# Transposes of the preceding slot put ahead of the fills in slots with value products, in a fused transformer kernel

**Profiler page.** The page is one execution under the profiler, slowest core; times in us unless marked ns, Lnnn a source line. Parts: engine busy times, 40 slices in busy tenths (PEclk is TensorE's granted clock), DMA queues, the critical chain, the costliest instruction groups (busy, mean ns, idle before and its releaser), DMA issues.

```text
span 1104.1 us, 25838 instructions
## 1 busy us (share of the span) xinstructions
PE 1066.0 (97%) x9382; PEld 894.6 (81%) x9382; DVE 706.7 (64%) x1718; ACT 819.6 (74%) x2561; POOL 509.1 (46%) x553
## 2 busy tenths in 40 slices
PE   7999999999999999999999999999999999999998
PEld 6787888888788788888888888888877888788776
DVE  6877766666766376755767566765667666655553
ACT  5877877876786487877778777787788757777656
POOL 2445444544553354544445445454545444444434
PEclk8999999999999999999999999999999999999999
DMA  9301000000000000000000000000000000000000
GB/s 237 114 1 43 2 5 1 1 1 7 5 2 8 7 2 5 7 8 2 1 5 8 7 2 1 5 8 7 2 5 2 7 1 2 1 1 5 5 1 13
DMA packets 13556, 15.13 MB, mean 14 GB/s; under 512 B 3253, under 2 KB 11193, under 8 KB 13433
## 3 DMA queue, kind: packets, MB, share of 16 engines
q1 hardware_dynamic: 12776, 11.19, 4.0%
q10 hardware_dynamic: 656, 2.31, 0.7%
HBM read 12.18 MB, written 1.31 MB: 12 GB/s over the span
## 4 chain that ended last, share of the span: by engine, by line
PE 82%; ACT 6%; DVE 6%; issue 4%; DMA 1%; POOL 0%; SPq 0%; ACTq 0%; DVEq 0%
PE s_bank L1081 15%; PE t_bank L1097 13%; PE o_bank L1142 13%; PE pa L1033 11%; PE y_bank L1160 8%; PE pb L1033 6%; ACT prob L570 4%; PE pa L1041 3%; DVE nmax L751 2%; PE pb L1041 2%; PE pb L1232 2%; PE o_bank L1132 1%; DVE qk_lo L819 1%; PE pa L1244 1%; DMA val_buf<-in_w_rem 1%
## 5 line engine op out<-in xcount | busy, mean ns | idle before, releaser
L484 POOL TENSOR_TENSOR prob<-prob,rinv 128x512 f32<-128x512 f32 (+2 forms) x416 | 427.4, 1048 | 543.4 <-DVE rinv L759 543.4
L570 ACT ACTIVATE prob<-s_bank,nmax 128x256 f32<-128x256 f32 (+2 forms) x832 | 382.9, 473 | 189.6 <-DVE nmax L751 188.6
L751 DVE TENSOR_REDUCE nmax<-s_bank 128x2 f32<-128x512 f32 (+2 forms) x416 | 267.0, 683 | 110.7 <-PE s_bank L1081 109.4
L585 ACT ACTIVATE pT<-t_bank 128x512 f32<-128x512 f32 (+1 forms) x416 | 224.0, 600 | 29.0 <-PE t_bank L1097 27.6
L1097 PE MATMUL t_bank<-ident,prob 128*128 128x128 f32 (+2 forms) x1664 | 215.1, 272 | 1.0 <-POOL prob L484 1.0
L1097 PEld LDWEIGHTS t_bank<-ident,prob 128*128 128x128 f32 (+2 forms) x1664 | 185.3, 141 | 8.2 <-issue 3.2
L570 ACT ACTIVATION_READ_ACCUMULATOR prob<-s_bank,nmax 128x1 f32 (+1 forms) x832 | 169.0, 203 | 0.0
L1142 PE MATMUL o_bank<-pT,val_buf 128*64 128x256 f32 x1280 | 156.8, 386 | 1.5 <-ACT pT L585 1.5
L759 DVE RECIPROCAL rinv<-rsum 128x2 f32<-128x2 f32 (+1 forms) x416 | 64.0, 161 | 138.4 <-ACT prob L570 137.1
L819 DVE TENSOR_TENSOR qk_lo<-pa,qk_hi 128x512 fp32r<-128x512 f32 x148 | 102.2, 691 | 36.5 <-ACT qk_hi L597 35.6
L1142 PEld LDWEIGHTS o_bank<-pT,val_buf 128*64 128x64 f32 x1280 | 84.3, 136 | 50.7 <-ACT pT L585 4.0
(11 more groups left out here) (236 smaller groups left out, 1858.3 us busy)
## 6 DMA issues: line engine op xcount, KB each, us to landing
wo<-in_w_o SPq DMA_DIRECT2D x2, 800.0 KB, 13.7
xs<-in_x SPq DMA_DIRECT2D x8, 160.0 KB, 2.3
second_buf<-in_w_main ACTq DMA_DIRECT2D x2, 640.0 KB, 4.4
out<-o_sb SPq DMA_DIRECT2D x8, 160.0 KB, 1.9
second_buf<-in_w_ctx SPq DMA_DIRECT2D x1, 960.0 KB, 13.0
second_buf<-in_w_rem ACTq DMA_DIRECT2D x2, 480.0 KB, 5.6
ctx_in<-in_ctx SPq DMA_DIRECT2D x8, 96.0 KB, 2.1
wf<-in_w_f SPq DMA_DIRECT2D x1, 400.0 KB
```

The lines of the kernel that those rows point to most:

```text
L484: pool.tensor_tensor(p, p, r, ALU.mult).then_inc(sems["norm_ready"], 1)
L570: last = act.activation(prob[0:min(q, P), i % RING, t * k:t * k + k], s_bank[i % 2][0:min(q, P), t * TOK:t * TOK + k], ACT.Exp, bias=nmax[ ...
L585: act.activation(pT[:, i % RINGT, :, 0:width], src, ACT.Copy).then_inc(sems["pT_ready"], 1)
L751: dve.tensor_reduce(nmax[0:q, i % RINGT, :], s_bank[i % 2][0:q, :].rearrange("p (t k) -> p t k", t=2)[:, :, 0:k], AX.X, ALU.max, negate=Tr ...
```

**Old kernel.**

- time, median of 3 runs (lowest to highest): 1103.89 us (1103.1 to 1104.93)
- the profiled execution: its own time, and its span: 1106.0 us, 1104.1 us
- TensorE busy, and mean granted clock: 1066.0 us (97%), 0.994
- ScalarE busy: 819.6 us (74%)
- VectorE busy: 706.7 us (64%)
- GpSimd busy: 509.1 us (46%)
- chain that ended last, by engine: PE 82%, ACT 6%, DVE 6%, issue 4%

**Computes.**

```python
x = cross_attention(layer_norm(x, g1, be1), layer_norm(x, g1, be1), wq1, wk1, wv1, wo1, bo1) + x   # "self", 20 heads of 64
x = cross_attention(layer_norm(x, g2, be2), context, wq2, wk2, wv2, wo2, bo2) + x                  # "cross", 20 heads of 64
x = geglu_ff(layer_norm(x, g3, be3), w_ff1, b_ff1, w_ff2, b_ff2) + x                               # width 640
# second stage, 8 heads of 20; enc is the first 252 context rows, ca the last 4
hs = _mha(x @ Wq, enc @ Wk, enc @ Wv)                                                              # "enc"
ca_q1 = jnp.einsum('btc,th->bch', ca, Wq_ca)[:, indices, :]
ca_hs1 = _mha(ca_q1, x, x)                                                                         # "ca"
ca_hs2 = _mha(ca_hs1 @ Wq, ca @ Wk_ca, ca @ Wv_ca)
out = (hs + ca_hs2) @ Wout + b_out + x
# attention in each of them:
scores = q @ k.T * SCALE; attn = softmax(scores); out = attn @ v
```

**Modification.** In slots that hold value products, TensorE issues the transposes of slot i-1 directly behind the value products, before the fills. In the other slots the order stays as it was. No other engine's program is changed.

```diff
@@ -1323,12 +1323,18 @@
                 ended = ends_group(i - 2)
                 if ended is not None:
                     values(ended)
+
+                before = SLOTS[i - 1].units if i >= 1 else ()
+                if ended is not None:
+                    for u in before:
+                        transposes(u)
                 keep_busy(i, slot.keep[2])
                 for bank_name, name, b in slot.fills:
                     fill(bank_name, name, b)
                 keep_busy(i, slot.keep[3])
-                for u in SLOTS[i - 1].units if i >= 1 else ():
-                    transposes(u)
+                if ended is None:
+                    for u in before:
+                        transposes(u)
                 for g in projected(i):
                     project(g)
```

**Predicted.** The prediction took TensorE, busy for 97% of the span, to bound the kernel, so only waits could move the time. Its terms, 6 + 2 - 3 = 5 us slower, gave 1109 us, with a range of 1099 to 1119 us.

**Outcome.** Run time went up by 1.7%.

| | before | after |
|---|---|---|
| time, median (lowest to highest) | 1104.16 us (1103.1 to 1104.93, 4 runs) | 1123.89 us (1120.16 to 1126.32, 4 runs) |
| span of the profiled execution | 1104.1 us | 1124.3 us |
| TensorE busy | 1066.0 us | 1067.8 us |
| mean granted clock of the profiled execution | 0.994 | 0.991 |

The ratio after to before is 1.0166, with a 95% interval of 1.0142 to 1.0189: slower by 19.7 us. TensorE's busy time grew by 1.8 us only; span less busy time grew from 38.1 to 56.5 us. So nearly all of the loss is idle time of TensorE.

The account below looks back on a forecast made before the run.

Parts of the forecast that it names:

- only waits can move the time: Whole kernel: TensorE is busy 97% of the span, its listed waits are some 35 us, and no instruction is added or removed.
- most of the delay is absorbed in the stretch of self attention that was read: Stretch shown: most of the fills' 1.04 us delay is absorbed by idle time before maxima and exponentials, with nothing left over.
- the count of places: Fill waits for the subtraction emptying pa (9 times) and score waits for it (3 times), if they follow values slots.
- 12 waits for VectorE's subtraction: Fills and scores waiting for pa to be emptied: each grows by up to 1.04 us, 12 us at most; half taken, 6 us.
- 2 us for waits on exponentials: The 14 waits of scores for exponentials, 6.5 us in the kernel before, were let grow by 2 us.
- Halving the shift of 1.04 us: Subtraction waits: 6 us taken of at most 12 us, since a waiting fill also lets the other engines catch up.
- The credit of 3 us for earlier transposes on ScalarE: ScalarE waited 33 times for transposes, 27.6 us, and gets them earlier; most ends in the wait for maxima, 3 us credited.
- the sum of 5 us: Net slowdown of the whole kernel: 6 us subtraction waits plus 2 us exponential waits less 3 us ScalarE credit.
- the two kinds that it counted: TensorE's waits for the subtraction that empties pa, given 6 us, and scores' waits for exponentials, given 2 us.

**Why the prediction had the direction right and the size wrong.**

The main cause: the transposes had given the other engines time to read the fills, the products that TensorE puts into the two PSUM banks pa and pb for later work. With them ahead, each fill of a values slot ends about 0.85 us later, and in 28 of the 104 values slots that is more than the slack of a reader. TensorE then waits: in 26 of the 28 the traces show the wait, for a reader of such a fill or for work that stands behind one. With the old order back in those 28 slots alone, the kernel took 1105.48 us, no different from the kernel before (1104.49; the ratio lies between 0.9988 and 1.0022); with the new order in those 28 alone, it took 1125.63 us, as with the change everywhere (1123.89).

- That no instruction is added, and that only waits can move the time, held in the main: TensorE's busy time grew by 1.8 us, its time not busy by 18.4 us.
- That most of the delay is absorbed in the stretch of self attention that was read held as well. That pair of slots lost nothing (5.77 and 4.71 us before, 5.70 and 4.71 after). It did not hold for every feed-forward fill: one in the fourth period cost 0.76 us, as a wait for exponentials.
- The step that failed is the count of places. The sum let only those waits grow that TensorE already had: 12 waits for VectorE's subtraction at half of 1.04 us each, 6 us, and 2 us for waits on exponentials. The waits on exponentials did grow by 2.0 us (6.5 to 8.5). Of the 12 waits for the subtraction only five grew by much, those behind a layer norm fill, by 0.88 us each, 4.4 us together; eight new ones came to 4.0 us, and the first of the program fell by 1.2 us. That the growth of this kind, 7.4 us, is near the 6 us is luck. (The listed waits of TensorE come to 33.8 us and not 35, and 12 times 1.04 us are 12.5; neither changes the forecast.) Kinds with no wait, or hardly any, before were left out: waits of pa fills for other readers (2.9 us more), scores that wait for other fills of the slot ahead of them (3.4 us more: 2.6 for the copy of one fill on VectorE, 0.8 with no releaser shown), and transposes that wait for the normalisation (2.5 us more). Slack of less than 0.85 us that is not yet zero shows in no list of waits.
- Halving the shift of 1.04 us because "a fill that waits also lets the other engines catch up" was wrong too, and so was the 1.04 us: the fills end 0.85 us later. At the fill that follows one of the layer norm fills the wait went from 0.63 to 1.50 us, the full shift, once in each steady period. With half of the transposes moved it was 1.06 us, and the kernel took 1109.44 us. Half the shift cost a quarter of the loss, which fits slacks that differ from slot to slot.
- The credit of 3 us for earlier transposes on ScalarE did not come. Its wait for transposes fell from 27.6 to 8.4 us, and its wait for pa fills rose from 18.4 to 66.0 us; its wait for maxima, in which the prediction let the gain end, fell from 188.6 to 162.6 us. ScalarE takes its work in a fixed order, and here one input came earlier and the next one later.
- The layer norm fill was not seen as the worst one. VectorE reads it ahead of the reciprocals and of the emptying of the other bank, so its delay held up three engines. In the trace the 18 slots with such a fill lost 10.4 us, some 2.5 us of it (an estimate) at half the clock. With the old order back in them the span was 1116.1 us, against 1123.0 us of the changed kernel at the same mean clock of 0.992: 6.9 us less.
- The clock was left out. A stretch at a granted clock of 0.50 (1.2 GHz) cost about 1.6 us, and which of the waits is followed by one differed from trace to trace. The profiled runs had a mean clock of 0.994 before and 0.991 after, so some 3 of the 20.2 us between the two spans are the clock's (an estimate).

Between the two profiled spans, 20.2 us apart, the sum of 5 us so missed some 9 us in kinds of waits that it left out, 3 us of credit that did not come, and 1.4 us in the two kinds that it counted; the last 1.8 us are the growth of TensorE's busy time.

That VectorE's order is the bottleneck by itself is refuted. With its reads of the layer norm fill moved behind the reciprocals and the subtraction, the wait of 1.50 us fell to 0.07 us, and the kernel took 1124.31 us all the same: ScalarE, which needs the layer norm result ahead of its copies of the transposes, became late instead. With the clock taken out (span times mean granted clock) that kernel was 3.0 us faster than the changed one, not the 6 to 9 us that were expected. What is late is the fill, and moving one reader hands the wait to the next.

What stays open: why the kernel with the old order in the 18 layer norm slots had a lower clock (0.977 to 0.992) than the changed kernel (0.991 to 0.998), although it waits less. Its gain of 6.9 us at the same clock came out as 1.5 us of time (1122.44 against 1123.89 us). The order of the transposes is shown as the cause of the waits; that the waits are what lowers the clock is not shown. No run separates the waits from the clock there.

**What to carry to other kernels.**

When work that nobody waits for is moved ahead of work that another engine must read, ask for each piece how long its readers had before TensorE needed them again, and count each place where that slack is smaller than the shift. The list of waits shows only the slack that is already gone; the timeline between the end of the fill and its next use shows the rest. Look first at fills whose reader stands early in a fixed queue, and at fills that the very next scores use. In a nearly full TensorE stream such independent work belongs between a product and the next use of its result, as the old order had it: here the wait of 0.63 us in front of one fill became 1.50 us when the transposes no longer stood there.

**What the runs showed of the hardware that was not expected.**

- The switch from value products straight to transposes cost nothing that the time shows: with the new order in 76 slots and the old one in the 28 that lost, the kernel took 1105.48 us, against 1104.49 us before. The weight load stands idle for 37.2 us in 96 places ahead of the transposes (3.2 us in 8 places before), but its idle time ahead of the first product of pa fills (the groups x_hi, w_hi) fell from 26.7 to 3.6 us; values slots without a late reader are about 0.05 us shorter. From the view of groups by line, the kernel before and then the kernel after:

```profile
L1033 PEld LDWEIGHTS pa<-x_hi,w_hi 128*128 128x128 f32 x224 | 42.3, 189 | 36.2 <-issue 26.7 <-DVE qk_lo L819 2.8 <-DVE w_st L717 0.8
```

```profile
L1097 PEld LDWEIGHTS t_bank<-ident,prob 128*128 128x128 f32 (+2 forms) x1664 | 182.0, 142 | 47.2 <-issue 37.2 <-POOL prob L484 7.6
...
L1033 PEld LDWEIGHTS pa<-x_hi,w_hi 128*128 128x128 f32 x224 | 42.6, 190 | 15.1 <-DVE qk_lo L819 4.9 <-issue 3.6 <-DVE val_buf L921 1.4
```

- Waits of less than a microsecond were followed by stretches at half the clock, in different places from kernel to kernel: mean clocks were 0.995 for the kernel before and 0.986 with the old order back in the slots with a layer norm fill. In that last kernel a wait of 0.88 us was followed by 3.2 us at a granted clock of 0.50. The Trainium skill, page "TensorE: Matmul & The Clock Gate", section "Terms", puts the penalty of a throttled stretch at its length times one less the ratio of the clock. The trace agrees: by that rule these 3.2 us cost 1.6 us (an estimate), and the slot was 1.6 us longer than in the kernel before (6.56 against 4.94 us). Over whole runs the rule takes out somewhat too much: span times mean clock of the changed kernel is 1114.2 us at 0.991 and 1116.1 us at 0.998.
- Whether the 76 slots without loss gain anything from the new order stays open. With the new order in them alone, span times mean clock is 1095.5 us against 1097.8 us before; but with the new order everywhere it is 1114.9 us, and with it in the 28 losing slots alone 1114.7 us.
